# SP requests a position's W2, W3, WL and bl ahead of its rows, from the fifth expert position on

**Profiler page.** The page is one execution under the profiler, slowest core; times in us unless marked ns, Lnnn a source line. Parts: engine busy times, 40 slices in busy tenths (PEclk is TensorE's granted clock), DMA queues, the critical chain, the costliest instruction groups (busy, mean ns, idle before and its releaser), DMA issues.

```text
span 553.4 us, 11172 instructions
## 1 busy us (share of the span) xinstructions
PE 485.7 (88%) x3804; PEld 417.5 (75%) x3805; DVE 216.8 (39%) x729; ACT 229.9 (42%) x551; POOL 141.1 (26%) x263
## 2 busy tenths in 40 slices
PE   1998986999999997449999999999999999899930
PEld 1987974777778776346677899898999989799930
DVE  3444633689777886540111111122122212212217
ACT  2743623666666654012222233333444444344414
POOL 0000101256766676530022222121221111111110
PEclk9999996899999998557999999999999999999985
DMA  7833792000000000059554465765878888899729
GB/s 234 260 118 104 270 382 88 2 1 31 31 24 22 29 31 31 29 172 273 136 149 124 150 187 174 227 194 156 250 215 226 257 255 252 261 280 269 225 81 281
DMA packets 66474, 89.64 MB, mean 162 GB/s; under 512 B 21750, under 2 KB 35936, under 8 KB 66422
## 3 DMA queue, kind: packets, MB, share of 16 engines
q1 hardware_dynamic: 61652, 80.23, 48.7%
q0 software_dynamic: 3792, 7.42, 4.0%
q10 hardware_dynamic: 978, 1.33, 0.9%
HBM read 70.41 MB, written 18.55 MB: 161 GB/s over the span
## 4 chain that ended last, share of the span: by engine, by line
PE 61%; DMA 24%; issue 5%; DVE 4%; SPq 2%; POOL 2%; ACT 1%; ACTq 0%; POOLq 0%; DVEq 0%
PE PS L986 17%; DMA results<-arena 14%; PE PS L976 9%; DMA slots<-pad 5%; PE PS L694 5%; PE PS L740 4%; PE PS L868 3%; PE PS L884 2%; PE PS L995 2%; PE PS L1005 2%; PE PS L697 2%; DMA W<-in_L_ffn_W_dram 2%; PE PS L728 2%; PE PS L805 2%; PE PS L838 2%
## 5 line engine op out<-in xcount | busy, mean ns | idle before, releaser
L986 PE MATMUL PS<-arena,W 128*128 128x128 f32 (+12 forms) x1024 | 163.6, 308 | 4.2 <-DMA W<-in_L_ffn_W_dram 4.1
L986 PEld LDWEIGHTS PS<-arena,W 128*128 128x128 f32 x1024 | 140.1, 191 | 21.9 <-issue 8.6
L677 ACT ACTIVATE arena<-PS,b12s 128x128 f32<-128x128 f32 (+12 forms) x128 | 50.9, 398 | 154.8 <-PE PS L986 154.8
L520 POOL DMA_INDIRECT results<-arena x48 | 45.8, 954 | 247.2 <-DVE arena L1382 92.6
L976 PE MATMUL PS<-arena,W 96*128 96x128 f32 (+12 forms) x512 | 80.7, 311 | 1.2 <-DVE arena L1367 1.2
L976 PEld LDWEIGHTS PS<-arena,W 96*128 96x128 f32 x512 | 71.3, 194 | 7.5 <-issue 4.2
L672 ACT ACTIVATE arena<-PS,b12s 128x128 f32<-128x128 f32 (+12 forms) x128 | 50.9, 398 | 28.2 <-PE PS L976 20.8
L1373 DVE COPY arena<-PS 64x128 f32<-64x128 f32 (+12 forms) x32 | 10.6, 330 | 112.6 <-PE PS L995 112.6
L740 PE MATMUL PS<-tokwT,arena 128*128 128x192 f32 x256 | 44.3, 327 | 0.9 <-issue 0.5
L740 PEld LDWEIGHTS PS<-tokwT,arena 128*128 128x128 f32 x256 | 41.2, 190 | 1.4 <-issue 0.8
L1382 DVE COPY arena<-PS 128x192 f32<-128x192 f32 (+1 forms) x32 | 14.1, 439 | 71.7 <-PE PS L1005 71.7
(11 more groups left out here) (203 smaller groups left out, 667.6 us busy)
## 6 DMA issues: line engine op xcount, KB each, us to landing
W<-in_L_ffn_W_dram SPq DMA_DIRECT2D x32, 1024.0 KB, 6.1
W<-in_L_ffn_W_dram SPq DMA_DIRECT2D x32, 384.0 KB, 4.4
slots<-pad SPq DMA_DIRECT2D x1, 9312.0 KB, 30.0
arena<-in_x_dram SPq DMA_DIRECT2D x16, 512.0 KB, 4.7
W<-in_L_ffn_W_dram SPq DMA_DIRECT2D x32, 128.0 KB
W<-results SPq DMA_DIRECT2D x3, 768.0 KB, 6.2
arena<-slots SPq DMA_DIRECT2D x10, 194.0 KB, 2.6
arena<-slots SPq DMA_DIRECT2D x19, 97.0 KB, 3.1
```

Of the source, the lines that this page charges most:

```text
L520: pool.indirect_dma_start(out=results, out_offset=bass.IndirectOffsetOnAxis(ap=xs[k % 4][0:rows, c, D:D + 1].bitcast(u32), axis=0), in_=yb ...
L677: act.activation(h2b[:, m, 0:W], PS[:, L2_BANKS[m], 0:W], ACT.Gelu, bias=b12s[:, 4 + m, k:k + 1]).then_inc(sem("g2"), 1)
L986: ins = pe.matmul(PS[:, L2_BANKS[m], 0:W], W2[slot][:, q, m * P:(m + 1) * P], h1b[:, q, 0:W], start=(q == 0), stop=(q == 3))
```

**Old kernel.**

| what | us |
|---|---|
| median of the runs | 551.68 |
| the profiled execution, its own time | 555.18 |
| its span in the trace | 553.4 |
| PE busy in the span | 485.7 (88%) |
| DMA in the chain of work that ended last | 24% of the span |

**Computes.**

```python
h = _L0_tok_ref(x, L0_tok_w, L0_tok_b)
h = concatenate([broadcast(cls_tok), h], axis=1)          # 32 x 65 x 192
h = h + attention(layernorm(h))
h = h + _L0_ffn_ref(layernorm(h), ...)

# _L0_ffn_ref: E, TOPK = 32, 2;  D, HID, BOT, OUT = 192, 512, 64, 192
scores = softmax(xt @ gate_w.T, axis=-1)
topk_w, topk_idx = top_k(scores, TOPK)
topk_w = topk_w / (topk_w.sum(-1, keepdims=True) + 1e-20)
h = gelu(einsum('nd,edh->enh', xt, W1) + b1[:, None, :])
h = gelu(einsum('enh,ehg->eng', h, W2) + b2[:, None, :])
z = einsum('eng,egb->enb', h, W3) + b3[:, None, :]
out_all = einsum('enb,ebo->eno', z, Wl) + bl[:, None, :]
sel = take_along_axis(out_all.transpose(1, 0, 2), topk_idx[:, :, None], axis=1)
y = (sel * topk_w[:, :, None]).sum(axis=1)
```

**Change tried.** From k = 4 on, SP issues the loads of W2, W3, WL and bl of position k before it waits for the scatter of position k - 4, and so before the load of the rows. For k < 4 the order stays. What each load waits for on its own account (the free weight buffer, the free `xs` buffer) stays too, and so do all bytes and all work of the other engines.

```diff
                 if k >= 4:
+                    load_rest(slot, e, sem(f"w2_in{slot}"), sem(f"w3_in{slot}"))
                     sp.wait_ge(sem(f"sent{k % 4}"), sent(k - 4))
                 sp.dma_start(xs[k % 4][:, 0:n, :], slots[bass.ds(base, n * P), :].rearrange("(c p) d -> p c d", p=P)).then_inc(sem(f"xs_in{k % 4}"), 16)
-                load_rest(slot, e, sem(f"w2_in{slot}"), sem(f"w3_in{slot}"))
+                if k < 4:
+                    load_rest(slot, e, sem(f"w2_in{slot}"), sem(f"w3_in{slot}"))
```

**Forecast.** PE was taken to set the pace, about 6.7 us a position. Its W2 waits should go, less what the rows give back: 4.1 - 1.9 = 2.2 us gained, forecast 549.5 us, range from 546.3 to 552.5.

**After the run.** Faster: a run takes 0.74% less time than it did.

| | before | after |
|---|---|---|
| median of 12 runs each, side by side | 552.57 us (550.10 to 556.97) | 549.34 us (546.57 to 555.57) |
| ratio, 95% interval | | 0.9926 (0.9901 to 0.9951) |
| profiled execution, its own time | 555.18 us | 549.63 us |
| its span | 553.4 us | 547.8 us |

The ratio is a gain of 0.74%, or 4.1 us of 552.57; the medians lie 3.2 us apart, and the two profiled executions 5.6 us. The ratio is taken over the fast executions alone, so it is not the quotient of the medians.

A forecast was written before the change was run, and what follows sets the result against it.

The forecast's parts named there:

- The main cause: In SP's load queue: W2 is held back until the slow scatter chain has moved; the change requests it some 7 us earlier.
- PE sets the pace of the stage: On PE, where the change acts: a 128-wide position is about 6.7 us of matmuls with no gap.
- The waits for W2 go: On PE: W2 requested some 7 us earlier, more than the longest wait of 1.89 us, removes four waits, 4.1 us.
- The rows would give back half: On PE: rows stay behind the scatter, so PE runs into waiting for them; 1.9 of the 4.1 us is lost.
- The strongest way to slower: Rows queue behind W2, W3, WL; weights stretch each of the last 14 scatters by 0.5 us, passed to PE: about 557 us.
- What slows the scatters: In the result scatters: each takes 5.7 to 6.6 us while weights load, against 2.32 us once they are over.

**Why the prediction was right on the time and too small on the gain.**

Forecast were 549.5 us from 551.68, a gain of 2.2 us; measured were 549.34 us, 3.2 us below its neighbours' median and 4.1 us by the ratio. The time lies in the range and the direction held; the gain was sized at about half to two thirds of what came. That the time itself came within 0.2 us of the forecast is in part luck: the forecast started from the median of three runs, which lay 0.9 us below the median of twelve, and that made up for most of the gain that it missed.

**The main cause, confirmed.** SP issues its loads in program order, and W2, which needed only a free weight buffer, stood behind a wait that belonged to the rows: the scatter of the results of four positions before. That scatter fell behind PE in the 128-wide positions, and W2 with it. With the request ahead of the wait, PE's four waits for W2 (4.1 us) and a later one for rows (0.72 us) are gone, layer 2 starts every 6.69 us, and the experts' stage is 277.9 us in place of 283.5. The same weights-first order but all of it behind the wait brought nothing (ratio 1.0022, 0.9986 to 1.0058), and in one of its two traces PE waited 4.5 us for rows (0.76 us in the other). The old order with a fifth buffer of rows, so that SP waits for the scatter one position earlier, brought the gain again (0.9903, 0.9857 to 0.9948; stage 277.4 us). For the time it is the wait that counts, not the order. One of the four waits fits less directly: the W2 behind the wait of 0.64 us at 505.57 us was requested at 494.10, when SP was held by no scatter, and took 11.4 us to land, while SP issued the loads of three positions one behind the other (483.13 to 498.0 us), after a late scatter. That the late scatter is behind this wait too is argued from the order of events and not shown.

**PE sets the pace of the stage: right.** The prediction had 6.7 us a position; the trace after has 6.69. With half of W2's bytes left out, PE had no late load either and the stage took 278.0 us, so that there was no more to gain here by moving loads.

**The waits for W2 go: right in kind, short in size.** The prediction counted the 4.1 us in the brackets of the waits. Layer 2 of the position at 446.53 us and that of the last one at 525.64 lie 79.1 us apart before, and 73.6 us after (446.58 to 520.14): 5.5 us. The waits listed by the profile, 4.1 for W2 and 0.72 for rows, make 4.9. The rest, some 0.7 us, lies in the intervals between the starts: each interval with a wait is longer than 6.69 us by its wait and 0.06 to 0.20 us more, and two without a wait are 6.75 and 6.79 us. Why is open.

**The rows would give back half: wrong.** This is the step that failed. The prediction took the rows to be needed 3.3 us after their scatter, with no slack, expected the scatters to stay one every 7 us, and took 1.9 us off the gain for it, "perhaps half" of 4.1, a size that no row gave. The trace before already had rows requested only 2.35 us ahead of their use (461.93 to 464.28 us) for which PE did not wait. The rows did land later after the change (median 5.0 us from request to landing between 440 and 490 us, against 3.3), as they now run behind W2. But the scatters kept up: in the trace before, ten intervals between scatters in a row were 7.30 us in the mean (410.68 to 483.72), in the trace after fourteen were 6.76 us (409.72 to 504.35), near PE's pace, and rows were requested earlier against their need. In the last fourteen positions the request stood 2.4 to 7.7 us ahead of the use before, and 6.1 to 8.9 us after. PE waited for no row behind those of the first position. The term of -1.9 us in the sum measured 0 in the one trace of the change.

**The strongest way to slower, about 557 us: its mechanism seen in part, none of its price.** It said that the rows would land later and that weights loading against every scatter would stretch it by 0.5 us, all passed to PE. The rows do land later, by 1.7 us in the median; the scatters of the last positions, on which the price was put, did not stretch (5.4 us in the median between 440 and 490 us, 6.4 before). The 34 scatters ahead of 440 us, most of them of wider positions, did: from 3.3 to 5.9 us in the median. That cost PE nothing there: the same layer 2 begins at 439.84 us before and at 439.89 after. The rows' slack took the later rows up.

**What slows the scatters, confirmed.** It was said that weight traffic does it: with 512 KB less of W2 a position the median fell from 6.4 to 2.8 us. The Trainium skill, page "DMA: Bandwidth & Descriptors", section "Issuing engines are not separate DMA queues", says that transfers started by different engines end up on the same 16 DMA engines and interleave there; a scatter started by GpSimd that more than doubles its time under loads started by SP agrees with that.

**Left open.** Why the scatters of the 128-wide positions keep pace after the change with the same bytes to move. What the traces have in common is the order in the queue. Where the rows are requested ahead of W2, POOL waited for an earlier scatter 14 times (before), 18 times (W3, WL and bl alone ahead of the wait) and 13 times (five buffers of rows); only with half of W2's bytes left out did it never wait. Where W2 is requested ahead of the rows, it was 7 times (the change), twice (W2 alone ahead of the wait), and 0 and 2 times (the order alone, that is W2, W3, WL and bl ahead of the rows but behind the wait, two traces). That is one trace for each count, and no run shows how the order would do it. It does not need the next scatter to leave ahead of W2: with the change it does (scatter at 464.00 us, W2 at 465.80), but with the order alone W2 went out 0.8 us ahead of the next scatter (452.99 and 453.75 us), and the scatters kept step all the same. Nor does their pace settle the time: with the five buffers they lagged at 7.4 us and the gain was there, and with the order alone they kept step in nearly all positions and the gain was not. Open is also whether W2 alone carries all of the gain: with it alone ahead, the ratio was 0.9959 (0.9914 to 1.0005), its trace as short as the change's (277.8 us); with W3, WL and bl alone ahead it was 0.9983 (0.9931 to 1.0035), with 2.1 us of waits for W2 left.

**What to carry to other kernels.**

On a queue that issues in program order, ask of each wait which of the loads behind it need it; the large load that needs none goes ahead, or the wait is pushed back by one more buffer. Read the ceiling from the trace first: the sum of the late loads on the bounding engine (4.9 us of 553 here) is about all that reordering can return. And before subtracting for "the next wait in line", read in all positions how long before its use that load is requested, and ask whether this lead will stay as it is.

**What was not expected of the hardware.**

The same kernel shows the late loads in one execution and not in the next: the kernel with W2, W3, WL and bl ahead of the rows but behind the wait took 547.93 to 560.75 us over ten runs, with a stage of the experts of 277.6 us in one trace and 283.1 us in the other, and the kernel before took 547.78 to 561.47 us in 31 runs. An indirect scatter of 128 rows landed in 2.32 us once no weights were loading, in 2.8 us in the median with half of W2, and in 6.4 us with all of it (medians between 440 and 490 us).
